# Issuing four broadcasts of a selective scan one turn earlier in TensorE's queue

## What was changed

In turn n, TensorE now spreads a row if n is one of the twelve states, and the row is that of the next such state. For states 3, 6, 9 and 12, each behind one of GpSimd's states, that is turn n - 2 in place of n - 1, in front of that turn's sums and its FFN piece. All other spreads keep their turn. The order of the spreads among themselves, and every other engine's program, stay the same.

```diff
                 for n in range(STATE + 2):
-                    if (1 if before is None else len(SPREAD)) <= n + 1 < STATE and n + 1 in DVE_STATES:
-                        spread_bc(g, n + 1)
+                    ahead = n + 1 if n + 1 in DVE_STATES else n + 2
+                    if (1 if before is None else len(SPREAD)) <= n + 1 < STATE and n in DVE_STATES:
+                        spread_bc(g, ahead)
                     for j in range(HALVES):
                         if Y_LAG <= n * HALVES + j < SUMS + Y_LAG:
                             add_y(n * HALVES + j - Y_LAG)
```

## The program it belongs to

```python
x_dbl = jnp.einsum('bld,ed->ble', xconv, W_x)
Bp = x_dbl[..., DT_RANK:DT_RANK + D_STATE]
Cp = x_dbl[..., DT_RANK + D_STATE:]
dt = jax.nn.softplus(jnp.einsum('blr,dr->bld', dt_low, W_dt) + b_dt)
def step(h, inp):
    dt_t, B_t, C_t, x_t = inp
    dA = jnp.exp(dt_t[..., None] * A)
    dBx = dt_t[..., None] * B_t[:, None, :] * x_t[..., None]
    h = dA * h + dBx
    y = jnp.einsum('bdn,bn->bd', h, C_t)
    return (h, y)
```

## Baseline

| what | before |
|---|---|
| median of 3 runs | 896.62 us |
| the profiled execution's own time | 899.04 us |
| its span in the profile | 896.7 us |
| mean granted TensorE clock | 0.951 |
| PE busy | 775.6 us (86%) |
| DVE busy | 700.8 us (78%) |
| ACT busy | 525.2 us (59%) |
| POOL busy | 417.4 us (47%) |

### One profiled run, no edit

One profiled execution on the slowest core, in us unless ns is written; L12 is line 12 of the kernel. 1 busy time (PEld: TensorE's weight loads), 2 busy tenths in 40 slices (PEclk: granted clock), 3 DMA queues, 4 the chain that ended last, 5 costly groups with the idle time before them and its releaser, 6 DMA issues.

```text
span 896.7 us, 14756 instructions
## 1 busy us (share of the span) xinstructions
PE 775.6 (86%) x4374; PEld 419.5 (47%) x4374; DVE 700.8 (78%) x1666; ACT 525.2 (59%) x2216; POOL 417.4 (47%) x295
## 2 busy tenths in 40 slices
PE   5678999999778799999878799999977889799974
PEld 2223565566323355556523355646632346455642
DVE  0788785799989776689999867679988978578871
ACT  2533575699643285499844366579854338339852
POOL 2497513444387441364268551444338743246400
PEclk9698999999999899999999999999999999799995
DMA  5332000002031100000222100000213100000000
GB/s 223 108 86 56 13 1 1 4 1 76 13 100 55 36 1 1 4 1 2 78 59 83 46 13 1 1 4 2 77 35 83 48 12 1 1 1 1 1 2 12
DMA packets 14523, 30.14 MB, mean 34 GB/s; under 512 B 1776, under 2 KB 2160, under 8 KB 14320
## 3 DMA queue, kind: packets, MB, share of 16 engines
q1 hardware_dynamic: 14448, 29.24, 11.0%
HBM read 27.92 MB, written 1.31 MB: 33 GB/s over the span
## 4 chain that ended last, share of the span: by engine, by line
PE 47%; DVE 29%; ACT 12%; issue 8%; POOL 3%; DVEq 0%; POOLq 0%; ACTq 0%
PE ps L542 11%; DVE h L1072 10%; PE ps L553 6%; ACT prob L847 5%; PE ps L566 5%; PE ps L637 4%; PE ps L464 4%; DVE d_bx L1061 3%; POOL hc L1343 3%; PE ps L380 3%; PE ps L663 2%; DVE prob_T L1152 2%; PE ps L434 2%; DVE n_max L1144 2%; DVE res L1275 2%
## 5 line engine op out<-in xcount | busy, mean ns | idle before, releaser
L847 ACT ACTIVATE prob<-ps,n_max 128x120 f32<-128x120 f32 (+1 forms) x768 | 268.9, 390 | 12.2 <-DVE n_max L1144 12.2
L1358 POOL TENSOR_TENSOR k_exp<-k_T,const_w 128x960 f32<-128x960 f32 (+1 forms) x92 | 167.1, 1838 | 175.3 <-ACT k_T L795 67.9
L542 PE MATMUL ps<-k_exp,q_T 128*128 128x480 f32 (+1 forms) x384 | 192.9, 587 | 0.8 <-DVE k_exp L1138 0.6
L1343 POOL TENSOR_TENSOR hc<-h,c_s 128x512 f32<-128x512 f32 x124 | 156.3, 1281 | 63.8 <-DVE h L1072 63.8
L847 ACT ACTIVATION_READ_ACCUMULATOR prob<-ps,n_max 128x1 f32 x768 | 179.6, 234 | 0.0
L464 PE MATMUL ps<-hc,const_w 128*128 128x512 f32 x248 | 137.5, 669 | 38.4 <-POOL hc L1343 37.6
L1144 DVE TENSOR_REDUCE n_max<-ps 128x4 f32<-128x480 f32 (+1 forms) x192 | 127.7, 665 | 40.7 <-PE ps L542 38.3
L1072 DVE TENSOR_TENSOR_SCAN h<-ps,d_bx 128x512 f32<-128x512 f32 x128 | 151.3, 1211 | 0.0
L553 PEld LDWEIGHTS ps<-const_w,prob 128*120 128x120 f32 (+1 forms) x768 | 87.6, 138 | 119.4 <-ACT prob L847 82.9
L767 ACT ACTIVATE ps<-dt,neg_a 128x508 f32<-128x508 f32 x128 | 87.0, 686 | 96.3 <-DVE h L1072 95.6
L1152 DVE COPY prob_T<-ps 120x512 f32<-120x512 f32 (+1 forms) x192 | 130.9, 682 | 11.7 <-PE ps L553 7.8
(11 more groups left out here) (151 smaller groups left out, 1024.6 us busy)
## 6 DMA issues: line engine op xcount, KB each, us to landing
c_s<-bc_rows SPq DMA_DIRECT2D x64, 256.0 KB, 3.2
b_s<-bc_rows SPq DMA_DIRECT2D x16, 256.0 KB, 4.4
rest_w<-rest_w_dram SPq DMA_DIRECT2D x1, 2761.0 KB, 11.2
x_pad<-x_pad_dram SPq DMA_DIRECT2D x4, 262.0 KB, 3.2
x<-x_tok_dram SPq DMA_DIRECT2D x4, 256.0 KB, 2.7
out_dram<-x SPq DMA_DIRECT2D x4, 256.0 KB, 2.0
mamba_w<-mamba_w_dram SPq DMA_DIRECT2D x1, 818.0 KB, 4.5
u<-conv_rep_dram SPq DMA_DIRECT2D x1, 512.0 KB, 5.3
```

The lines of the kernel that those rows point to most:

```text
L542: nc.tensor.matmul(S[k % NS][:, 0:HQ * keys], q_T[:, s * LEN:(s + 1) * LEN], k_exp[s % 2][:, q * HQ:(q + 1) * HQ, 0:keys], start=True, sto ...
L847: ex = nc.scalar.activation(prob[k % NP][:, h_, 0:keys], S[k % NS][:, h_ * keys:(h_ + 1) * keys], ACT.Exp, bias=n_max[k % NP][:, h_:h_ + 1 ...
L1343: nc.gpsimd.tensor_tensor(hc[i % (2 * NM)][:, :], h[n % NM][:, j, :], c_s[n % NCS][:, :], ALU.mult).then_inc(m_hc, 1)
L1358: nc.gpsimd.tensor_tensor(*masked_k(s, half, 2, ATTN[a]["keys"]), ALU.mult).then_inc(at[a, "km"], 1)
```

## On the chip

The kernel now needs 1.4% less time.

The kernel after takes 884.57 us, the median of 4 runs (884.25 to 885.75), beside 897.3 us before (895.41 to 898.45): a ratio of 0.9862, 95% interval 0.9842 to 0.9883. It was profiled in a run of 885.75 us. Twelve later runs of the same kernel took 888.43 us in the median (885.16 to 890.66) beside 897.42, a ratio of 0.9910 (0.9887 to 0.9934). How the two figures belong together is the main matter of what follows.

A forecast was written before the change was run, and what follows sets the result against it. VectorE was taken to set the pace in the Mamba scans; net gains of 1.6 + 1.6 + 1.2 + 3.8 = 8.2 us, with about half a microsecond allowed as loss at pass ends, gave 889.0 us, range 885.5 to 893.5.

The forecast's parts named there:

- the four waits: Mamba scans, VectorE before states 3, 6, 9 and 12: 14.5 us of idle time should nearly all go where it arises.
- the wait of 3.02 us: VectorE behind a sum and an FFN product: about half taken back in its stretch, leaving 1.6 us in passes 2 and 4.
- a net gain of 3.8, 1.6, 1.2 and 1.6 us in the four passes: Scan passes 1 to 4: what stays of the removed waits after later waits take some back, 8.2 us in all.
- only the next spread: Spreads of states 7, 10, 13 stay behind two sums and the FFN product, which hang on GpSimd; not all gain stays.
- half a microsecond: Passes' ends, which feed attention: an allowed loss of half a microsecond or so.
- a higher clock as a possibility: Stretch of the 3.02 us wait: a busier TensorE might keep its higher clock; no size given.
- The stated way to a slower kernel: TensorE waits before the early spread, sums slip, clock falls in more places, later spreads come later: about 900 us; slower 0.03.

## Looking back

### Why the prediction was right about the waits and missed the time

The main cause of the faster kernel is that in each of the four passes of the scan VectorE no longer waits for four spreads (TensorE's matmuls that put a state's B row on all partitions). At equal clock the change is worth 7.4 us. Most of the rest of the 12.7 us first measured is TensorE's clock, which stood at its upper level for more of those four runs.

**How the two were parted.** For 95 runs, of the kernels before and after and of five variants, the span and the mean granted clock c are known. With two levels, one half of the other, the time at the lower level is 2 (1 - c) times the span. Within the kernels, taken together, a run with 1 us more at the lower level took 0.24 us longer. Brought to 80 us at the lower level, the mean spans are 893.7 us before (41 runs), 886.3 after (16 runs), 889.9 with the first pass alone changed (4), 888.5 with the later passes alone (10), 892.5 for the kernel before with filled gaps (9), and 887.2 with the spreads ahead of the FFN piece alone (11). As they came, the 41 runs of before had 85.4 us at the lower level and the first four after had 68.0. Those 17.4 us x 0.24 give 4.2 of the 12.0 us between the mean spans (895.0 and 883.0); twelve more runs of the changed kernel had 79.5 us at the lower level, and a mean span of 886.4. The kernel before ran 18 times on one chip and 22 times on another; brought to 80 us, the two sets come to 893.8 and 893.5 us, so the chip makes no difference that counts. This is a regression: the 7.4 us carry an uncertainty of 0.8 us or so. With each kernel's own slope (0.28 before, 0.18 after) they stay 7.4, but the clock's share of the first difference is anything from 3 to 5 us. That the clock does cost time on the path was shown directly: two extra matmuls in a gap near the end of three passes, with nothing else changed, took the kernel before from 897.65 to 892.31 us.

**Right: the waits stood behind a queue and not behind data.** The forecast was that the four waits vanish where they arise, since the bank was free and only older work was ahead of the spread. In the trace the wait of 3.02 us before state 9 is 0, and VectorE's idle time before its products went from 16.4 to 7.4 us.

**In part: how much of the gain stays.** The forecast was a net gain of 3.8, 1.6, 1.2 and 1.6 us in the four passes, 8.2 in all. The first pair of profiles gave 3.01, 1.60, 0.39 and 1.60, 6.60 in all. Over the eight kept profiles (without the later passes that had the spreads behind the sums) the passes with the new order are shorter by 2.9 us in the first pass (50.5 against 53.4 us) and by 0.9 us in each later one (55.7 against 56.6 us), 5.6 in all; so the terms of the first pass and, as a sum, of the later ones were too large. The comparison at equal clock gives 7.4 us for the whole kernel, and 3.8 and 5.2 for the first pass and for the later ones changed by themselves. These two add up to 9.0, so the split between passes is good to a microsecond or two at best; the traces do not show where the difference between 5.6 and 7.4 lies.

**Missed: the clock is inside the waits too.** The wait of 3.02 us, from which the forecast for the second and fourth pass was worked out, stood behind a sum of 2.07 us and an FFN product of 1.54 us at a granted clock of 0.55. In a profile of the kernel before with two extra matmuls late in each pass, with the same order of spreads, the two took 1.13 and 1.02 us at 1.00 and the wait was 1.61 us. Its later passes took 56.05 us, only 0.2 us more than the 55.85 to 55.90 us of ten of the twelve later passes with the new order. The new order thus gains least where the clock is high. Where it is low, it keeps the slow instructions off VectorE's path: in the second pass after the change the sum and the FFN product took 1.95 and 1.91 us at 0.52, and the product of state 9 did not wait.

**Incomplete: what takes it back.** The forecast named only the next spread, behind sums that hang on GpSimd. That wait did appear (1.46 us before state 10). But of the twelve later passes with the new order only the three in which the sum ahead of it ran at the lower clock had it, with 1.36 to 1.46 us; before state 7 it was 0.54 to 0.56 us in ten passes and 1.51 in two. The forecast missed a second thing that takes time back. Behind the scans of state 10, VectorE adds the FFN output to the residual, and both inputs lie in SBUF. Here is the addition in the third pass after the change, and GpSimd's products around it:

```profile
475.83 3.44 DVE L1073 TENSOR_TENSOR_SCAN h<-ps,d_bx 128x512 f32<-128x512 f32 x3
479.19 4.07 DVE L1079 TENSOR_TENSOR res<-out_f,x 128x512 f32<-128x512 f16 x1
```

```profile
475.46 2.35 POOL L1330 TENSOR_TENSOR d_bx<-u,b_s 128x1024 f32<-128x1024 f32 x1
477.78 4.93 POOL L1344 TENSOR_TENSOR hc<-h,c_s 128x512 f32<-128x512 f32 x4
```

Before the change this addition took 1.18 us in every pass. Now it took 2.50, 4.07 and 2.51 us, and it ended 0.55 us behind GpSimd's last product (483.26 and 482.71). VectorE came earlier by the waits it had lost, and stood inside the addition until the run of products was through. The Trainium skill states this in "SBUF — State Buffer", section "Who interferes with whom": a VectorE instruction with two SBUF inputs contends with a GpSimd instruction that reads SBUF. The trace agrees. It accounts for the third pass, where 2.2 us less idle time and 0.75 us less on a small operation behind the addition met 2.9 us more in it, and for the passes with the spreads behind the sums, where the addition stayed at 1.16 to 1.17 us and a pass was as short although up to 1.90 us of wait were left. The later passes with the spreads ahead of the sums, twelve in four profiles, agree: in ten the addition took 2.50 to 4.08 us and the pass 55.85 to 55.90, and in two, the ones with 1.51 us of wait before state 7, it took 1.16 and 1.18 us and the pass 54.67 and 54.70. That the addition is the cause and not a mark of it was read from the traces; no run changed it alone.

**Wrong: the step from the scans to the whole kernel.** The forecast let everything outside the passes keep its time but for half a microsecond, and named a higher clock as a possibility without a price or a place in the range of 885.5 to 893.5. Outside the passes the two profiled executions differ by 6.5 us. Of this 4.7 us lie between the ends of passes 2, 3 and 4 and the first score maximum behind them, where the same sums took 3.61 or 2.35 us, and 1.2 us ahead of the fourth pass; in each of these places the clock was lower before than after. The first result, 884.57 us, fell below the range; the repetition, 888.43, fell into it. The step that failed is thus the time lost to the low clock, a term that the sum left out. It was taken as a constant of the kernel, but between the kernel before and the first four runs after it differed by some 17 us at the lower level, about 4 us of time. Without these 4 us the first result would have lain in the range; that those four runs met a high clock was chance as far as the twelve later runs show (79.5 us at the lower level, against 68.0). The runs of the kernel before alone ranged from 887.34 us at a clock of 0.966 to 900.09 at 0.949, which its first three runs, from 895.41 to 898.45, had not shown.

**The stated way to a slower kernel did not occur.** TensorE does wait at the early spreads until VectorE has read the bank (0.78 us before the one for state 9), but that time was idle before as well, and the sums behind it came no later for it.

### What to carry to other kernels

When an engine waits for a short operation that sits in another engine's in-order queue behind work that itself waits, try issuing the short one as soon as its buffer is free; here this delayed nothing else. Count the gain only up to the next wait on the slower partner (here GpSimd's products), since an engine that arrives earlier also meets that partner in places where it did not, such as an addition with both inputs in SBUF. And look at the clock of the rows from which a wait is priced: at the upper clock the wait of 3.02 us was one of 1.61. Before pricing a change of one per cent, read the granted clock of several runs of the unchanged kernel: if it differs among them, a difference in time between two small sets is part clock, and the two can be parted by comparing runs at equal clock.

### What the runs showed of the hardware that was not expected

- TensorE's clock did not follow from the instructions near by. The kernel before ran from 887.34 to 900.09 us with mean clocks from 0.945 to 0.966, and the last sums of the third pass, after the same idle times of 2.12 and 0.58 us, took 3.61 us in the kernel before and 2.35 in the kernel after. The Trainium skill, "TensorE: Matmul & The Clock Gate", section "What's actually happening", says of the first rise of the clock in a kernel that its moment differs from run to run. These runs show such differences in the middle of a kernel too: in two executions of the kernel after, the same four instructions after 0.58 us of idle time took 2.35 and 3.64 us.
- Adding work made the kernel before faster: two matmuls in an idle gap (2.12 us in the profile), in three places, took off 5.3 us (ratio 0.9951, 0.9923 to 0.9980).
- A VectorE addition with two SBUF inputs took 1.17, 2.5 or 4.07 us according to when it met a run of GpSimd's products. In the 4.07 us it outlasted the rest of a run of four products, not one of them. Where it took 1.18 us, it was GpSimd's four products that took 5.39 us instead of 4.93.
